# A triple-gate kernel: pooling by whole tiles, the first gate part by ScalarE, and the pixel gate's transfers issued by SyncE

### What does this kernel compute?

```python
def _zpool(z):
    return jnp.stack([z.max(axis=1), z.mean(axis=1)], axis=1)
def _gate(z, w, b):
    return jax.nn.sigmoid(_conv7(_zpool(z), w, b))
...
mean = x.mean(axis=(0, 2, 3), keepdims=True)
var = x.var(axis=(0, 2, 3), keepdims=True)
x_norm = (x - mean) * jax.lax.rsqrt(var + EPS)
x_norm = x_norm * bn_w.reshape(1, -1, 1, 1) + bn_b.reshape(1, -1, 1, 1)
x1 = jnp.transpose(x_norm, (0, 2, 1, 3))
o1 = jnp.transpose(_gate(x1, wH, bH) * x1, (0, 2, 1, 3))
x2 = jnp.transpose(x_norm, (0, 3, 2, 1))
o2 = jnp.transpose(_gate(x2, wW, bW) * x2, (0, 3, 2, 1))
o3 = _gate(x_norm, wS, bS) * x_norm
out = (o1 + o2 + o3) / 3.0
return x + gamma * out
```

### What does the change do?

ScalarE writes the sigmoids twice, in float32 and as the first bfloat16 part; GpSimd then does three operations for the split where it did five. `normed` holds two tiles of two halves where it held one; the two kinds of maxima are taken for a whole tile (2048 elements) in every other step. The turning of the maxima is cut in two, one step apart, and mean and maximum taps of the channel gate change places. The copies of the picked gates into `gw_stack` stand behind a normalising, the first two groups ahead of `scale`. The transfers to and from `via_s` are issued by SyncE instead of ScalarE; the reload of a unit follows its store by one step instead of two; LEAD is 26. Several small tensors share memory. `leave_gate_s` and `spread_gate_s` stood in ScalarE's block with a wait on `gates_ready`; only their place and that wait differ, so their removed lines are left out here.

```diff
@@ -46,21 +46,21 @@
     SQ = 32
     WBLOCKS = W // SQ
     UNITS = TILES * HALVES
-    LEAD = 25
+    LEAD = 26
...
-    W_MAX, S_MAX, S_MEAN = after_turn(1), after_turn(2), after_turn(3)
-    TURNED, SPLIT_AT, SIGMOID, PICK_AT, STACK = after_turn(1), after_turn(3), after_turn(4), after_turn(5), after_turn(6)
+    W_MAX, S_MEAN, S_MAX = after_turn(1), after_turn(2), after_turn(3)
+    TURNED, C_TURNED = after_turn(1), after_turn(2)
+    SPLIT_AT, SIGMOID, PICK_AT, STACK = after_turn(3), after_turn(4), after_turn(4), after_turn(6)
+    LEAVE_S, FIRST_S = after_turn(5), {t + 6 + part: part for t, part in TURN.items()}
     S_ROWS = {4 * g - 4: g for g in range(1, GROUPS) if g != GROUPS // 2}
-    S_ROWS.update({step: 0 if part == UP else GROUPS // 2 for step, part in STACK.items()})
-    POOLS = range(11, 14)
-    H_CONV = {14 + n: range(2 * n, 2 * n + 2) for n in range(TAPS)}
+    S_ROWS.update({step: 0 if part == UP else GROUPS // 2 for step, part in FIRST_S.items()})
+    assert all(s >= 4 * g - 4 for s, g in S_ROWS.items() if g)
+    POOLS = range(10, 13)
+    H_CONV = {13 + n: range(2 * n, 2 * n + 2) for n in range(TAPS)}
...
-        normed = sb("normed", [P, HALVES, TPX])
-        fold2 = sb("fold2", [P, QUADS, QPX])
+        normed = sb("normed", [P, 2, HALVES, TPX])
...
@@ -290,6 +292,26 @@
             sp.dma_start(pools[:, :, :], kept[N - 1]).then_inc(pools_in, 16)
             sp.wait_ge(consts, CONSTS)
 
+            def leave_gate_s(m, part):
+
+                sp.wait_ge(ws_split, (half_count(m, part) + 1) * SPLIT)
+                for b in range(2):
+                    sp.dma_start(via_s[OUT_ROWS[part], :, b * W // 2:(b + 1) * W // 2],
+                                  ws_parts[b * H // 2:(b + 1) * H // 2, :, C // 2:]).then_inc(s_left, 16)
+
+            def spread_gate_s(m, g):
+
+                if g % PICKS == 0:
+                    sp.wait_ge(s_left, 32 * (half_count(m, g // PICKS) + 1))
+                rows = pix[SROW:KROWS, g % 2, :].rearrange("a (r w) -> a r w", w=W)
+                gate_s = via_s[g * GROWS:(g + 1) * GROWS].rearrange("r a w -> a r w")
+                sp.dma_start(rows, gate_s).then_inc(s_rows[g % 2], 16)
+
+                skip = ROWS if g == 0 else 0
+                rows = pix[KROWS:KSAME, g % 2, skip * W:].rearrange("a (r w) -> a r w", w=W)
+                before = via_s[g * GROWS - ROWS + skip:(g + 1) * GROWS - ROWS].rearrange("r a w -> a r w")
+                sp.dma_start(rows, before).then_inc(s_rows[g % 2], 16)
+
             def step(j, here, after, first=False, last=False):
 
                 if not last:
@@ -297,6 +319,10 @@
                     sp.wait_ge(z_scaled, (j + 1) * 3)
                     sp.dma_start(pools[:, :, :], kept[after]).then_inc(pools_in, 16)
                 for s in range(UNITS):
+                    if s in S_ROWS and not (last and S_ROWS[s] == 0):
+                        spread_gate_s(j + 1 if S_ROWS[s] == 0 else j, S_ROWS[s])
+                    if goes(LEAVE_S, s, False, last):
+                        leave_gate_s(gate_image(j, LEAVE_S[s]), LEAVE_S[s])
                     r, f = divmod(s, HALVES)
                     late = dve_adds(s + 1) if last else 0
                     sp.wait_ge(added, unit(j, r, f) + 1 - late)
@@ -304,15 +330,16 @@
                         sp.wait_ge(dve_added, late)
                     sp.dma_start(out_t[here, r][:, f], image[:, r, f]).then_inc(stored[s], 16)
 
-                    b = (s - 2) % UNITS
+                    b = (s - 1) % UNITS
                     r, f = divmod(b, HALVES)
-                    if s >= 2 and not last:
+                    if s >= 1 and not last:
                         sp.wait_ge(stored[b], 16 * (j + 1))
                         sp.dma_start(image[:, r, f], x_t[after, r][:, f]).then_inc(reloaded[b], 16)
-                    if s < 2 and not first:
+                    if s < 1 and not first:
                         sp.wait_ge(stored[b], 16 * j)
                         sp.dma_start(image[:, r, f], x_t[here, r][:, f]).then_inc(reloaded[b], 16)
-
+            leave_gate_s(0, UP)
+            spread_gate_s(0, 0)
             step(0, N - 1, 0, first=True)
             with sp.Fori(1, N - 1) as j:
                 step(j, j - 1, j)
...
@@ -424,19 +449,18 @@
             def split(m, part, first=False):
 
                 n = half_count(m, part)
-                pool.wait_ge(ws_gate, 2 * (n + 1))
+                pool.wait_ge(ws_gate, SIGMOIDS * (n + 1))
                 if not first:
                     pool.wait_ge(picked, HALVES * n)
                     pool.wait_ge(s_left, 32 * n)
-                for a in range(PARTS):
-
-                    pool.tensor_tensor(ws_parts[:, a, :], gate_ws[:, :], zeros[:, :], ALU.add
-                                       ).then_inc(ws_split, 1)
-                    if a + 1 < PARTS:
-                        pool.wait_ge(ws_split, SPLIT * n + 2 * a + 1)
-                        pool.tensor_tensor(gate_ws[:, :], gate_ws[:, :], ws_parts[:, a, :], ALU.subtract
-                                           ).then_inc(ws_split, 1)
-                        pool.wait_ge(ws_split, SPLIT * n + 2 * a + 2)
+                pool.tensor_tensor(ws_parts[:, 1, :], gate_ws[:, :], ws_parts[:, 0, :], ALU.subtract
+                                   ).then_inc(ws_split, 1)
+                pool.wait_ge(ws_split, SPLIT * n + 1)
+                pool.tensor_tensor(gate_ws[:, :], gate_ws[:, :], ws_parts[:, 0, :], ALU.subtract
+                                   ).then_inc(ws_split, 1)
+                pool.wait_ge(ws_split, SPLIT * n + 2)
+                pool.tensor_tensor(ws_parts[:, 2, :], gate_ws[:, :], ws_parts[:, 1, :], ALU.subtract
+                                   ).then_inc(ws_split, 1)
 
             def add_x(j, s, last=False):
                 r, f = divmod(s, 2)
@@ -527,11 +551,12 @@
             def normalise(m, k, f, first=False):
                 if not first:
                     act.wait_ge(reloaded[k * HALVES + f], 16 * m)
-                if not (first and k == 0):
-
-                    act.wait_ge(c_maxed, unit(m, k, f) - 1)
-                    act.wait_ge(c_summed, unit(m, k, f) - 1)
-                act.activation(normed[:, f, :], image[:, k, f, :], ACT.Identity, scale=col(A, f), bias=col(D, f)
+                if f == 0 and not (first and k < 2):
+
+                    act.wait_ge(c_maxed, tile(m, k) - 1)
+                    act.wait_ge(w_maxed, tile(m, k) - 1)
+                    act.wait_ge(c_summed, unit(m, k, 0) - 2)
+                act.activation(normed[:, k % 2, f, :], image[:, k, f, :], ACT.Identity, scale=col(A, f), bias=col(D, f)
                                ).then_inc(normed_ready, 1)
 
             def csum_leaves(m, part, first=False):
@@ -543,48 +568,34 @@
 
             def take_pools(m, part, first=False):
 
-                act.wait_ge(pools_flat, half_count(m, part) + 1)
+                act.wait_ge(w_flat, half_count(m, part) + 1)
                 if not first:
                     act.wait_ge(ws_conv, half_count(m, part))
-                rows, new = NEW_ROWS[part], NEW[part]
-                act.activation(z_w[rows, 0, PAD:PAD + C], conv_ps[0:new, C:2 * C], ACT.Identity).then_inc(z_ready, 1)
-
-            def stack_gates(m, part, first=False):
+                rows = NEW_ROWS[part]
+                act.activation(z_w[rows, 0, PAD:PAD + C], conv_ps[rows, C:2 * C], ACT.Identity).then_inc(z_ready, 1)
+
+            def stack_first(m, part, first=False):
 
                 act.wait_ge(picked, HALVES * (half_count(m, part) + 1))
                 if not first:
                     act.wait_ge(gates_ready, unit(m - 1, TOP + 2, 0) if part == UP else unit(m, 0, 0))
+                stack_new(part, slice(0, 2))
+
+            def stack_new(part, groups):
+                stack = gw_stack[:, part * PICKS:(part + 1) * PICKS, :].rearrange("p g (f c) -> p f g c", f=HALVES)
+                picked_ps = turn_ps[:, :, :].rearrange("p f (i c) -> p f i c", i=PICKS)
+                act.activation(stack[0:OLD, :, groups], picked_ps[0:OLD, :, groups], ACT.Identity,
+                               bias=col(ONES)[0:OLD]).then_inc(w_stacked, 1)
+
+            def stack_rest(m, part):
+
                 g = part * PICKS
                 old = min(PICKS, GROUPS - 1 - g)
-                ones = col(ONES)
                 stack = gw_stack[:, :, :].rearrange("p g (f c) -> p f g c", f=HALVES)
                 picked_ps = turn_ps[:, :, :].rearrange("p f (i c) -> p f i c", i=PICKS)
-                act.activation(stack[0:OLD, :, g:g + PICKS], picked_ps[0:OLD], ACT.Identity, bias=ones[0:OLD]
-                               ).then_inc(w_stacked, 1)
                 act.activation(stack[OLD:KBOTH, :, g + 1:g + 1 + old], picked_ps[OLD:KBOTH, :, 0:old], ACT.Identity
                                ).then_inc(w_stacked, 1)
-
...
+                stack_new(part, slice(2, PICKS))
...
@@ -613,10 +625,13 @@
                 act.wait_ge(ws_conv, n + 1)
```

(165 more changed lines are left out.)

29 lines of the change are left out of this document (13 added, 16 removed).

### What does the profiler show before the change?

One profiled execution on the slowest core, in us unless ns is written; L12 is line 12 of the kernel. 1 busy time (PEld: TensorE's weight loads), 2 busy tenths in 40 slices (PEclk: granted clock), 3 DMA queues, 4 the chain that ended last, 5 costly groups with the idle time before them and its releaser, 6 DMA issues.

```text
span 2800.3 us, 56487 instructions
## 1 busy us (share of the span) xinstructions
PE 1880.0 (67%) x18900; PEld 1247.9 (45%) x18900; DVE 2643.7 (94%) x2399; ACT 2002.0 (71%) x2399; POOL 2224.8 (79%) x1273
## 2 busy tenths in 40 slices
PE   4665565466464776767767777777777777777764
PEld 4665565466454443334433344333444434344331
DVE  7999999999998999999999999999999999999997
ACT  5888788778776676777767677676676777767764
POOL 8999999999997477776777767777676777777766
PEclk8787788788776776776766766667666676766775
DMA  9999899889970288888888888888888888888885
GB/s 337 410 372 332 303 319 337 319 299 332 326 275 12 83 297 289 288 298 298 296 288 291 291 301 293 285 297 293 296 296 283 295 294 303 294 288 296 294 281 205
DMA packets 250054, 811.13 MB, mean 290 GB/s; under 512 B 47866, under 2 KB 53284, under 8 KB 249892
## 3 DMA queue, kind: packets, MB, share of 16 engines
q1 hardware_dynamic: 220504, 797.70, 81.5%
q10 hardware_dynamic: 29388, 10.92, 1.5%
HBM read 532.19 MB, written 276.34 MB: 289 GB/s over the span
## 4 chain that ended last, share of the span: by engine, by line
POOL 59%; issue 29%; DVE 6%; PE 2%; ACT 1%; POOLq 1%; DMA 1%; ACTq 0%; DVEq 0%; SPq 0%
POOL image L444 36%; POOL scaled L403 15%; POOL fold L407 3%; POOL ws_parts L433 2%; DVE cmax_b L760 1%; DVE normed L700 1%; POOL gate_ws L437 1%; DVE wmax L755 1%; DVE scaled L777 1%; DVE gates_ps L680 1%; POOL z_h L419 1%; POOL z_h L422 1%; PE csum_ps L813 1%; DVE wmax L693 0%; POOLq L443 0%
## 5 line engine op out<-in xcount | busy, mean ns | idle before, releaser
L444 POOL TENSOR_TENSOR image<-image,scaled 128x1024 f32<-128x1024 f32 x499 | 1176.4, 2363 | 491.7 <-DVE scaled L777 490.2
L601 ACT ACTIVATE scaled<-image,small 128x1024 f32<-128x1024 f32 x502 | 621.5, 1238 | 364.8 <-POOL image L444 364.7
L534 ACT ACTIVATE normed<-image,small 128x1024 f32<-128x1024 f32 x512 | 631.2, 1233 | 144.8 <-issue 93.5
L755 DVE TENSOR_REDUCE wmax<-normed 128x8 f32<-128x1024 f32 x512 | 617.0, 1205 | 88.6 <-ACT normed L534 88.4
L494 ACT ACTIVATE normed<-image,small 128x1024 f32<-128x1024 f32 x512 | 590.0, 1152 | 77.0 <-issue 16.4
L760 DVE TRANSPOSE_TENSOR_REDUCE cmax_b<-normed 128x32 f32<-128x1024 f32 x512 | 634.7, 1240 | 0.0
L777 DVE TENSOR_TENSOR scaled<-gates_ps,scaled 128x1024 f32<-128x1024 f32 x502 | 599.3, 1194 | 15.6 <-ACT scaled L601 10.1
L403 POOL TENSOR_TENSOR scaled<-image 128x1024 f32<-128x1024 f32 x256 | 604.3, 2372 | 7.3 <-DVE wmax L693 4.6
L680 DVE SCALAR_TENSOR_TENSOR gates_ps<-image,small,gates_ps 128x1024 f32<-128x1024 f32 x480 | 594.1, 1285 | 0.0
L875 PE MATMUL csum_ps<-normed,mean_strip 128*32 128x128 f32 x8192 | 441.6, 350 | 207.1 <-ACT normed L534 201.3
L985 PE MATMUL gates_ps<-pix,gw_stack 54*128 54x512 bf16 (+2 forms) x1024 | 427.7, 503 | 191.6 <-DVE scaled L777 181.1
(11 more groups left out here) (99 smaller groups left out, 1332.3 us busy)
## 6 DMA issues: line engine op xcount, KB each, us to landing
image<-in_x SPq DMA_DIRECT2D x256, 1024.0 KB, 7.4
out<-image SPq DMA_DIRECT2D x512, 512.0 KB, 3.8
image<-in_x SPq DMA_DIRECT2D x480, 512.0 KB, 5.0
kept_pools<-pools ACTq DMA_DIRECT2D x16, 384.0 KB, 2.3
pools<-kept_pools SPq DMA_DIRECT2D x16, 384.0 KB, 4.6
pix<-via_s ACTq DMA_DIRECT2D x240, 12.0 KB
bands<-via_lines SPq DMA_DIRECT2D x1, 2688.0 KB, 13.1
via_s<-ws_parts ACTq DMA_DIRECT2D x64, 24.0 KB, 2.4
```

The costliest lines, as they stand in the source:

```text
L444: pool.tensor_tensor(image[:, r, f, :], image[:, r, f, :], scaled_unit(s, last), ALU.add).then_inc(added, 1)
L534: act.activation(normed[:, f, :], image[:, k, f, :], ACT.Identity, scale=col(A, f), bias=col(D, f)).then_inc(normed_ready, 1)
L601: act.activation(scaled_unit(s, last), image[:, r, f, :], ACT.Identity, scale=col(A3, f), bias=col(D3, f)).then_inc(scaled_ready, 1)
L755: dve.tensor_reduce(wmax[:, f, k * ROWS:(k + 1) * ROWS], normed[:, f, :].rearrange("p (r w) -> p r w", w=W), AX.X, ALU.max)
```

### How fast was the old version?

| | before |
|---|---|
| median of 3 runs | 2801.09 us |
| profiled execution | 2802.03 us |
| its span | 2800.3 us |
| VectorE (DVE) busy | 2643.7 us, 94% |
| GpSimd (POOL) busy | 2224.8 us, 79% |
| ScalarE (ACT) busy | 2002.0 us, 71% |
| TensorE (PE) busy | 1880.0 us, 67% |
| mean DMA rate | 290 GB/s |

### Did it help?

Change in run time: -1.7%.

The changed kernel takes 2750.17 us (median of 4 runs, 2749.75 to 2754.18), the kernel before, run beside it, 2799.91 us (2796.68 to 2802.3). The ratio is 0.9828, with a 95% interval of 0.9812 to 0.9843: 50 us less, where 93 were forecast.

What follows compares the result with a forecast made beforehand. VectorE was taken to set the pace in the second sweep, with stops; 2801 - 65 (stops) - 41 (merging) + 7 (costs) = 2702 us, rounded up to 2708 for the DMA engines; range 2670 to 2762 in 8 of 10 cases.

Steps and rivals of the forecast that it cites:

- What bounds the kernel: Second sweep: VectorE sets the pace, three instructions a unit nearly without break; 3.39 us undisturbed, 3.65 us on average.
- The stops: VectorE's row maxima waiting for ScalarE's normalising, 5.7 us an image: 4.3 us back, 65 us over 15.2 images.
- What takes the stops away: Ahead of VectorE's row maxima: transfers off ScalarE, maxima turned a step earlier, a tile more buffer give three quarters back.
- The merging: VectorE's maxima in the second sweep: two instructions less a tile, some 85 ns fixed each, 243 tiles, 41 us saved.
- The shorter split and the two extra sigmoids: On GpSimd and ScalarE: sigmoids take ScalarE's slack, the split gives GpSimd some, both off VectorE's path.
- TensorE's eight turns and seven taps in one step: On TensorE: turns and maximum taps sharing a step cause a stop of perhaps 0.3 us an image, 5 us.
- The way to the other side: SyncE's queue: pixel transfers delay stores and reloads 3 us eight times an image, 140 of 360 us reaching normalising; slower 0.11.
- The 2835 us: Time forecast if SyncE's in-order waits delayed stores and reloads and 140 of the 360 us reached normalising.
- the 7 us of the sum: Costs added against the gains: about 2 us for one more filling unit, 5 us for TensorE's stop.

### Why was the prediction right in the direction and the range, and too large in the gain?

Two parts of the change were undone alone and together: the pixel gate's transfers put back on ScalarE, and GpSimd's split put back to five operations with one writing of the sigmoids. The ratios are against the kernel before; the second number is the sum of VectorE's waits between 1400 and 2600 us, which was 63.1 us in the kernel before.

| | split of five operations | split of three |
|---|---|---|
| transfers by ScalarE | 0.9892, 55.4 us | 0.9777, 38.8 us |
| transfers by SyncE | 0.9936, 70.3 us | 0.9828, 50.7 us (the change) |

**The main cause of the measured 50 us is therefore the sum of two gains, less one loss.** With the two-tile buffer, whole-tile maxima and the new order alone the kernel is 30 us faster. The short split gives another 32 us (30 with the transfers on SyncE). Moving the transfers to SyncE costs 14 us (12 with the long split). Of the first 30 us the merging of two maxima into one instruction is worth 21 to 29: 21 us when it alone was undone in the changed kernel, 29 by the undisturbed steps.

- *What bounds the kernel: VectorE, with stops in each image.* Right. An undisturbed step went from 3.385 to 3.325 us. VectorE is busy 95% of the span, 94% before.
- *The stops: three quarters of 5.7 us an image back, 65 us.* This is the first step that failed. The wait ahead of the row maxima went fully, from 63.8 us between 1400 and 2700 us to nothing. But VectorE got other stops: 29.9 us for the gates of an image's first tile, 16.5 us for ScalarE's product, 4.3 us for other gates, between 1400 and 2600 us. Together these are 50.7 us where the same stretch of the kernel before has 63.1. At 117 and 114 us an image that is 6.2 and 4.8 us, so 1.4 us an image came back and not 4.3: over 15.2 images about 20 us.
- *What takes the stops away: the transfers leave ScalarE, maxima are turned earlier, the buffer is larger.* Right for the wait that it named, wrong for the time. With SyncE sending the gate, VectorE has no wait at the row maxima even with the long split, but its waits in all are longer for it: 70.3 us against 55.4 with the long split, 50.7 against 38.8 with the short one. The move shifted stops to other places. What shortened them was the short split: with the transfers on ScalarE it takes the wait at the row maxima from 42.2 to 11.8 us, where the kernel before has 59.2.
- *The merging: 85 ns an instruction, 41 us.* The mechanism is right, the size is not. The undisturbed steps show 60 ns a step, or 29 us over 486 steps; taken out of the changed kernel the merging was worth 21 us, as some of it was spent in waits. The 85 ns came from a 512-element reduction of the first sweep (685 ns), whose slope to 1206 ns at 1024 is 1.02 ns an element; 1206 and 2266 ns for 1024 and 2048 elements give 1.035. The Trainium skill, in "VectorE: DVE Perf Modes", section "The TRN2 errata", says that such operations pay a fixed cost per instruction, about 150 cycles at 0.96 GHz, so that one large tile pays it once. By the recorded durations the trace agrees (2 x 1206 - 2266 = 146 ns); but neighbouring instructions overlap in part, and only 60 ns of start-to-start time were saved for each instruction left out.
- *The shorter split and the two extra sigmoids lie off VectorE's path.* Wrong, and with 30 us a larger error than the merging. With the long split put back alone, GpSimd's additions come later, ScalarE's product waits for them, and VectorE's wait behind ScalarE goes from 16.5 to 34.2 us. In the kernel before, the short split alone brings only 4 us, since ScalarE then waits at its copies for TensorE and for the landing of the transfer that it has just issued. The part is worth its 30 us only in the new order.
- *TensorE's eight turns and seven taps in one step: a stop of 0.3 us an image.* Wrong in its place and its size. VectorE's waits for other gates, 4.3 us, all stand where the H gate is convolved, nine or ten steps from this one. The turns and taps come back through ScalarE: its wait for the convolutions grew from 11.9 to 51.2 us between 1400 and 2600 us. Behind it, in the upper half, VectorE waits about 1 us in each image, 10.2 of the 16.5 us. That turns and taps in one step make TensorE late is read from its unbroken work there, 11.8 us long; its granted clock in that stretch, 0.54 where the lower half has 0.81, may have a share too, and no run separates the two.
- *The way to the other side: SyncE, through late stores and reloads.* Right in the engine and wrong in what it delays. ScalarE's wait for reloads is 6.6 us in 1200. It is the pixel gate that comes late: it leaves 3.5 us after the split is done, since SyncE first waits for an addition, a store and a reload. TensorE then waits 14.3 us for it, right ahead of the jump of its loop. When the gate leaves one step earlier, and is read one step earlier for an image's first tiles, the kernel takes 2719.0 us, 29 us less, and the wait at the change of image falls from 29.9 to 5.6 us. So the move to SyncE cost 14 us as it was placed, and a better place in the same queue gives 29. The 2835 us named for this case leave out the 7 us of the sum; with them it is 2842. Whether an earlier place in ScalarE's order would give as much was not tried.

That 2750 us lies in the range of 2670 to 2762 is partly luck. The largest term, the stops, was put 45 us too high and the merging 12 to 20; the 30 us of the split, which the sum put at nothing, made up for a part. With the transfers moved and the split left long the kernel takes 2779.6 us, outside the range.

What remains open: how the two-tile buffer, the new order, the earlier reload and the lead of 26 divide the 30 us less the merging; none was run alone.

### What carries over to other kernels?

When a wait ahead of the bounding engine is taken away, ask what sets the next one: here 63.1 us of waits in a stretch of 1200 became 50.7 at other places, more than half of them at the change of image. A small transfer that another engine needs at a fixed step should be issued where its data are ready, not behind larger work in the same in-order queue; a step's difference was worth 29 us in 2750. And an operation of an engine with idle time is off the path only if no other engine waits for it in order: two operations of 0.6 us on GpSimd, twice an image, were worth 30 us in one order of the work and 4 in another.

### What did the runs show of the hardware that was not expected?

TensorE pauses behind the jump of its loop, and how long depends on what stands ahead of it. At the change of image it stood 1.55 us in "issue" in the changed kernel; with two images to a turn, 1.69 us where the jump is and nothing where it is not, and the kernel gained 11.5 us for 7 jumps fewer. With the transfer ahead of the jump on time the pause was 0.55 us. The Trainium skill, in "Runtime: NRT & Kernel Launch", section "Instruction fetch mechanics", says that a taken branch to code outside the fetched window must wait for that code to be fetched. The trace agrees, and shows what fits such a fetch. The profile has a DMA queue of kind "instruction", with 144 packets and 2.36 MB in the changed kernel and 136 packets with two images to a turn. In the changed kernel one of its packets starts at each of the 13 changes of image with a jump, 2.5 to 2.7 us before TensorE's next matmul; one of them starts between 1976.9 and 1977.0 us, and TensorE goes on at 1979.51. With two images to a turn it is there at the 6 changes with a jump, and at the 7 without one inside the loop none starts in the 4.5 us ahead. The profile does not name the engine that a packet is for; that it comes with the jumps alone speaks for TensorE. With the transfer on time it starts between 1956.7 and 1956.8 us, while TensorE still has over 2 us of matmuls to do before its pause, and so most of it is hidden. So the pause is what TensorE's remaining matmuls leave uncovered of the 2.5 us from the start of a fetch; in that kernel these were up to 3.5 us in single images.
